# Finding an expert's tokens with one-hot matmuls over 64 or over 128 partitions

## The chip, the cores and the metric

The kernel runs on one NeuronCore of a Trainium2 chip. The metric is device time in microseconds (us) from the start to the end of one execution. The engines have short names in the profile: PE is TensorE (matmuls; PEld is its weight loads), DVE is VectorE, ACT is ScalarE, POOL is GpSimd and SP is SyncE, which here only issues transfers.

## What is computed

A vision transformer over 64 images, a memory layer, and at the end a feed-forward layer with a shared part and 16 routed experts. The change lies in the last. Each expert takes the `cap` tokens with the highest probability for it:

```python
probs = jax.nn.softmax(logits, axis=-1)
flat_probs = probs.transpose(2, 0, 1).reshape(En, T)
scores, tok_idx = jax.lax.top_k(flat_probs, cap)
toks = xf[tok_idx]
h = jax.nn.gelu(jnp.einsum('ecd,edh->ech', toks, w1) + b1[:, None, :])
y = jnp.einsum('ech,ehd->ecd', h, w2) + b2[:, None, :]
y = y * scores[..., None]
routed = jnp.zeros_like(xf).at[tok_idx.reshape(-1)].add(y.reshape(-1, Dn))
shared = jax.nn.gelu(xf @ sw1 + sb1) @ sw2 + sb2
out = (routed + shared).reshape(Bn, Sn, Dn)
```

Here there are T = 64 x 229 = 14656 tokens, 16 experts, `cap` = 916, and rows of 128 values.

## The kernel before

All of it is in `tail_phase`, the last phase, which begins at about 3066 us. The order of work on each engine is written out by hand; engines wait for each other by semaphores only, and each engine runs its instructions in order.

The shared part runs over 32 pairs of images (n = 0 to 31). For each pair PE does `up` (four f32 matmuls of 458 columns, each done in two passes, L1756), ACT the gelu, PE `down` (16 f32 products in 32 passes of 128 columns, L1768), DVE adds the result to the residual (`total_of`, L1973), and ACT sends it out. POOL adds the bias of the second layer to the residual beforehand (L1950), as far ahead as the sums allow, since it waits for the sum of pair n // 2 - 1 before it touches pair n.

Beside pairs 1 to 12 DVE searches, bit by bit, the probability above which an expert's 916 tokens lie. Beside pair 13 it forms the running count of chosen tokens. The counts go to HBM and come back in another form: a tile `run64` of 64 partitions, one for each block of 229 tokens, with 16 experts of 232 values (the running count of each token in the block, the count ahead of the block, split in two, and the block's number). SP issues these transfers in five groups of 1, 1, 2, 4 and 8 experts. `run64` lies in the memory that held the probabilities (`prob`) during the search.

Beside pairs 16 to 31 the tokens of experts 0 to 15 are found, one expert to a pair:

- `one_hot(e)` on DVE (L2057, L2060) makes from `order` (the numbers 0 to 921) and the first and last place of each block (`first`, `last`, L2051 and L2054, once to a group) a matrix of 64 partitions x 922 places, one where the place lies in the block. It is stored as bf16 in the tile `z_wide`.
- `find(e, r)` on PE (L1808), r = 0 to 3, multiplies 2 x 120 places of it with `run64` of the expert: two bf16 matmuls with 64 rows, 120 columns of weights and 232 moving columns. So each place gets the counts of its block. It goes in turn to the PSUM banks C and X.
- `tokens(e, r)` on DVE (L2068 to L2078) reads these 2 x 120 rows and works out the token of each place. A find waits until the tokens of two rounds earlier are done.

The order on PE for one pair is `up` 0-1, find 0, `up` 2-3, find 1, `down` 0-1, find 2, `down` 2-3, find 3, where the `up` is that of the next pair. On DVE it is tokens 0, tokens 1, `one_hot` of the next expert, tokens 2, `total_of`, tokens 3.

POOL gathers the rows of the found tokens from HBM (L1923, 8 indirect DMAs for each expert): first those of 13 experts. After that and when the shared part has been sent it scatters: 8 indirect DMAs that add to the output (L1934) for each expert, as soon as the expert's weighted result `y` is there (L1981 and L1984 on DVE). The gathers of the last three experts stand between the scatters, two behind each of the first twelve experts'. The expert units run on PE from n = 32 on, two to an expert: `turn_x` (transposes, L1779), `up` and `down`. Four `y` buffers tie them to the scatters.

Of the kernel before, what the change touches and what calls it, by code (L numbers as in the profile page):

```python
# [13 lines left out]
BF16 = mybir.dt.bfloat16  # L14
# [6 lines left out]
B, D, HEADS, HD = 64, 128, 8, 16  # L21
# [19 lines left out]
def wait(eng, sem, value):  # L41

    if isinstance(value, int) and value <= 0:
        return
    eng.wait_ge(sem, value)
# [1559 lines left out]
E = 16  # L1605
CAP = T // E
EH = 512
BLK = L
ROW = D + E
RUN = BLK + 3  # L1610
# [5 lines left out]
XL = 120  # L1616
SLOTS = WL + XCOLS[3] + XL
FIRST_BIT = 1
LAST_BIT = FIRST_BIT + 2 * (BITS // 5) - 1
# [4 lines left out]
def tail_phase(nc, g, A, out):  # L1624

    UNITS = 2 * E
    with ExitStack() as ctx:
        s = Sems(nc, ctx, "load_w load ew0 ew1 gel_pad eb2 bias up gelu down sum0 sum1 sent0 sent1 "
                 "r_max r_sub r_exp r_sum r_inv r_prob r_turn r_copy scored table "
                 "t_set t_cand t_pre t_count t_total t_step t_gt t_tie t_pref t_off t_need t_sel t_run t_runoff "  # L1630
                 "t_first t_rel t_start t_final save0 save1 save2 save3 save4 back0 back1 back2 back3 back4 "
                 "bounds hot found local inside placed token turned copied y done0 done1 "
                 + " ".join(f"x{e}{m}" for e in range(E) for m in range(2)))
        W = T // 8

        def sb(name, shape, dt=F32):
            return ctx.enter_context(nc.sbuf_tensor("z_" + name, shape, dt))
# [6 lines left out]
        mx, total = sb("max", [TL, 2, B]), sb("total", [TL, 2, B])  # L1644
        prob_run = sb("prob_run", [128, E * RUN // 2])
        prob = prob_run[:, 0:W]
        run64 = prob_run[0:B, :].bitcast(BF16).rearrange("p (e n) -> p e n", n=RUN)
        runx = sb("runx", [128, 8, RUN], BF16)
        wide = sb("wide", [128, 2 * W])
        gt, tie = wide[:, 0:W], wide[:, W:2 * W]  # L1650
        first, last = sb("first", [B, E]), sb("last", [B, E])
        by_eighth = wide[0:TL, 0:2 * B * E].rearrange("p (c q k e) -> p c q k e", c=2, q=8, k=8)
        run = sb("run", [128, W])
        same, ahead = sb("same", [128, 128]), sb("ahead", [128, 128])
        cand, pre = (sb(n, [128, 1], I32) for n in ("cand", "pre"))
        cnt, n_gt, need, zero = sb("cnt", [128, 1]), sb("n_gt", [128, 1]), sb("need", [128, 1]), sb("zero", [128, 1])
        before, block_no = sb("before", [128, 8]), sb("block_no", [128, 8])
        slot, order = sb("slot", [XL, 8]), sb("order", [B, SLOTS])
        hot = [gt[0:B, p * SLOTS // 2:(p + 1) * SLOTS // 2].bitcast(BF16) for p in range(2)]
        local, inside, junk = sb("local", [XL, 4]), sb("inside", [XL, 4]), sb("junk", [XL, 4, BLK])  # L1660

        old = g.h[:].rearrange("p t d -> p (t d)")
# [20 lines left out]
        save, back = [s[f"save{n}"] for n in range(5)], [s[f"back{n}"] for n in range(5)]  # L1683
        group = {e: n for n, es in enumerate(GROUPS) for e in es}

        def wait_summed(eng, pair):
            for p in range(2):
                wait(eng, summed[p], (pair - p) // 2 + 1)

        def bits_of(n):  # L1690
            if not FIRST_BIT <= n <= LAST_BIT:
                return []
            at = (n - FIRST_BIT) // 2 * 5
            return [at, at + 1, at + 2] if (n - FIRST_BIT) % 2 == 0 else [at + 3, at + 4]
# [4 lines left out]
        with nc.Block() as block:  # L1699
            @block.sync  # L1700
            def _(sp):
                for dst, src in ((sw1, "sw1"), (sb1, "sb1"), (sw2, "sw2")):
                    sp.dma_start(dst[:], A[src]).then_inc(s["load_w"], 16)
                for dst, src in ((same, "same_expert"), (sb2, "sb2"), (ahead, "ahead"), (block_no, "block_no"), (slot, "slot"),
                                 (order, "order"), (eb1, "eb1")):
                    sp.dma_start(dst[:], A[src]).then_inc(s["load"], 16)
                sp.wait_ge(s["scored"], 2)
                for c in range(2):
                    n = TL - c
                    sp.dma_start(g.table[:, D:ROW].rearrange("(b l) e -> l b e", l=L)[c * TL:c * TL + n],  # L1710
                                 g.logits[0:n, c]).then_inc(s["table"], 16)
                sp.wait_ge(s["t_final"], 3)

                def write(n):
                    for e in GROUPS[n]:
                        sp.dma_start(g.counts[e].rearrange("(k b) n -> k (b n)", k=8),
                                     runx[e::E].rearrange("p b n -> p (b n)")).then_inc(save[n], 16)

                def read(n):
                    sp.wait_ge(save[n], 16 * len(GROUPS[n]))  # L1720
                    for e in GROUPS[n]:
                        sp.dma_start(run64[:, e, :], g.counts[e]).then_inc(back[n], 16)

                write(0)
                write(1)
                write(2)
                read(0)
                write(3)
                read(1)
                read(2)  # L1730
                write(4)
                read(3)
                read(4)
                sp.wait_ge(s["up"], 4 * 23)
                sp.dma_start(eb2, A["eb2"]).then_inc(s["eb2"], 16)
                wait_summed(sp, 24)
                for e in range(E):
                    if e >= 2:
                        wait(sp, s["down"], PAIRS + 2 * e - 2)
                    sp.dma_start(ew1[e % 2], A["ew1"][e]).then_inc(ew[e % 2], 16)  # L1740
                    sp.dma_start(ew2[e % 2], A["ew2"][e]).then_inc(ew[e % 2], 16)

            @block.tensor
            def _(pe):
# [54 lines left out]
                def find(e, r, turned):  # L1799
                    n_r = 4 * e + r  # L1800
                    if r == 0:
                        wait(pe, s["t_start"], 1)
                        wait(pe, s["hot"], 2 * (e + 1))
                    wait(pe, s["token"], n_r - 1)
                    wait(pe, s["copied"], turned)
                    for t in range(2):
                        at = r // 2 * WL + XCOLS[r % 2 * 2 + t]
                        mm = nc.tensor.matmul((C, X)[r % 2][0:XL, t * 256:t * 256 + RUN], hot[e % 2][:, at:at + XL],  # L1808
                                              run64[:, e, :], start=True, stop=True)
                    mm.then_inc(s["found"], 1)  # L1810

                pe.wait_ge(s["load_w"], 48)
# [3 lines left out]
                for n in range(PAIRS + UNITS):  # L1816
                    bits, e = bits_of(n), expert_of(n)
# [94 lines left out]
            def _(pool):  # L1912
# [32 lines left out]
                                            ALU.mult).then_inc(s["scored"], 1)  # L1945
                pool.wait_ge(s["load"], 112)
                for n in range(PAIRS):
                    wait_summed(pool, n // 2 - 1)
                    h2 = g.h[0:TL, 4 * n:4 * n + 4, :]
                    nc.gpsimd.tensor_tensor(h2, h2, sb2[:].unsqueeze(1).to_broadcast([TL, 4, D]),  # L1950
                                            ALU.add).then_inc(s["bias"], 1)
# [13 lines left out]
            def _(dve):  # L1965
# [79 lines left out]
                def one_hot(e):  # L2045
                    n = group[e]
                    es = GROUPS[n]
                    if e == es[0]:
                        dve.wait_ge(back[n], 16 * len(es))
                        at = slice(es[0], es[-1] + 1)  # L2050
                        nc.vector.tensor_tensor(first[:, at], run64[:, at, BLK], run64[:, at, BLK + 2],  # L2051
                                                ALU.add).then_inc(s["bounds"], 1)
                        dve.wait_ge(s["bounds"], 2 * n + 1)
                        nc.vector.tensor_tensor(last[:, at], first[:, at], run64[:, at, BLK - 1],  # L2054
                                                ALU.add).then_inc(s["bounds"], 1)
                        dve.wait_ge(s["bounds"], 2 * n + 2)
                    nc.vector.tensor_scalar(hot[e % 2], order[:], first[:, e:e + 1], None,  # L2057
                                            ALU.is_ge).then_inc(s["hot"], 1)
                    dve.wait_ge(s["hot"], 2 * e + 1)
                    nc.vector.scalar_tensor_tensor(out=hot[e % 2], in0=order[:], scalar=last[:, e:e + 1],  # L2060
                                                   in1=hot[e % 2], op0=ALU.is_lt, op1=ALU.mult).then_inc(s["hot"], 1)
# [50 lines left out]
                for n in range(PAIRS + UNITS):  # L2112
                    bits, e = bits_of(n), expert_of(n)
# [26 lines left out]
def constants(np):  # L2140

    p = np.arange(128)
    same = (p[:, None] % E == p[None, :] % E).astype(np.float32)
    first = np.array([m * WL + c for m in range(2) for c in XCOLS])
    return {
        "same_expert": same, "ahead": same * (p[:, None] // E < p[None, :] // E).astype(np.float32),
        "slot": (first[None, :] + np.arange(XL)[:, None]).astype(np.float32),
        "order": np.repeat(np.arange(SLOTS, dtype=np.float32)[None], B, 0),
        "block_no": (p[:, None] // E * 8 + np.arange(8)[None, :]).astype(np.float32),
    }  # L2150

# [56 lines left out]
```

## Time and profile before

| | us |
|---|---|
| three runs | 3664.78, 3652.66, 3659.69 |
| median | 3659.69 |
| the profiled execution | 3660.88 |
| its span, first to last instruction | 3659.1 |
| PE busy in it | 3379.4 (92%) |
| DVE busy | 2384.5 (65%) |
| ACT busy | 2018.8 (55%) |
| POOL busy | 2279.2 (62%) |

The mean granted clock of TensorE over the span is 0.975 of full speed. The profile is of one execution. It lists for each instruction its start and its duration; matmuls are pipelined, their ends are modelled, and the distance from one start to the next says more than the duration. "Idle before" is the time for which an engine stood before an instruction, with what released it; "issue" is time for which no wait shows. The chain of the work that ended last is followed back from the last instruction, at each step to what released it or to the instruction before it on its engine.

### The profile page before, as it was taken

How to read it: one execution, taken by the hardware profiler on the slowest of the kernel's cores; microseconds unless marked ns; L12 is line 12 of the kernel's file. 1: busy time of each engine (PE TensorE's matmuls, PEld its weight loads, DVE VectorE, ACT ScalarE, POOL GpSimd, SP SyncE). 2: the span in 40 equal slices, each digit the busy share in tenths (PEclk: the TensorE clock that was granted, in tenths of full speed). 3: DMA queues.
4: the chain of work that ended last, by engine and by line, in shares of the span. 5: the costliest groups of instructions: out<-in, count | busy, mean ns of one | idle time of the engine just before them, and what ended most of it. 6: DMA issues, size and time to landing. Idle time of an engine off the chain costs nothing. (4 is left out here: it accounts for less than half of the span.)

```text
span 3659.1 us, 87958 instructions
## 1 busy us (share of the span) xinstructions
PE 3379.4 (92%) x29756; PEld 2580.2 (71%) x29756; DVE 2384.5 (65%) x6229; ACT 2018.8 (55%) x3948; POOL 2279.2 (62%) x2634
## 2 busy tenths in 40 slices
PE   7999999989999899999999999999899898999983
PEld 4577787777787677777777777777544686766762
DVE  2267777657777666777766677766698677885110
ACT  0156666656666665666665666667465464323331
POOL 0356664576666386666548666637598684377886
PEclk9999999999999999999999999999999899999997
DMA  6856675046766315766703666640111133143443
GB/s 221 271 110 127 127 132 104 9 84 127 132 129 127 60 28 105 129 127 127 131 12 61 123 128 127 130 82 1 39 33 27 54 83 58 35 105 74 68 62 32
DMA packets 456073, 342.26 MB, mean 94 GB/s; under 512 B 70659, under 2 KB 440171, under 8 KB 455595
## 3 DMA queue, kind: packets, MB, share of 16 engines
q1 hardware_dynamic: 404419, 275.69, 38.9%
q10 hardware_dynamic: 24224, 46.44, 3.9%
q0 software_dynamic: 27136, 16.42, 3.4%
q8 instruction: 159, 2.61, 0.3%
q14 instruction: 135, 1.11, 0.1%
HBM read 227.68 MB, written 109.29 MB: 92 GB/s over the span
## 5 line engine op out<-in xcount | busy, mean ns | idle before, releaser
L795 DVE TENSOR_REDUCE a_neg_max<-a_S 99x4 f32<-99x788 f32 x1024 | 1003.7, 980 | 484.9 <-PE a_S L346 481.3
L558 ACT ACTIVATE a_shared<-a_St 99x792 f32<-99x792 f32 (+1 forms) x1024 | 851.2, 831 | 637.2 <-PE a_St L363 626.0
L363 PE MATMUL a_St<-a_q_st,a_k_st 99*99 99x198 bf16 (+1 forms) x4096 | 527.8, 251 | 55.4 <-DMA a_q_st<-a_max_rows 39.1
L346 PE MATMUL a_S<-a_k_st,a_q_st 96*99 96x197 bf16 x4096 | 538.7, 254 | 39.4 <-DVE a_neg_max L795 39.4
L346 PEld LDWEIGHTS a_S<-a_k_st,a_q_st 96*99 96x99 bf16 x4096 | 390.0, 126 | 255.0 <-DVE a_neg_max L795 216.8
L382 PE MATMUL a_O<-a_shared,a_v_aug 99*32 99x198 f32 (+1 forms) x8192 | 464.8, 339 | 0.4
L363 PEld LDWEIGHTS a_St<-a_q_st,a_k_st 99*99 99x99 bf16 (+1 forms) x4096 | 390.3, 126 | 84.9 <-DMA a_q_st<-a_max_rows 48.1
L707 POOL CAST a_parts<-a_q_k 128x792 bf16<-128x792 f32 x128 | 107.8, 842 | 321.3 <-issue 281.2
L382 PEld LDWEIGHTS a_O<-a_shared,a_v_aug 99*32 99x32 f32 (+1 forms) x8192 | 247.0, 110 | 84.3 <-issue 1.8
L687 POOL CAST a_max_parts<-a_neg_max 99x32 bf16<-99x32 f32 x128 | 26.8, 210 | 406.7 <-DVE a_neg_max L795 406.7
L498 PEld LDWEIGHTS a_O<-a_w,a_shared 128*99 128x99 f32 x2048 | 243.2, 167 | 40.8 <-issue 23.1
L498 PE MATMUL a_O<-a_w,a_shared 128*99 128x128 f32 x2048 | 265.6, 273 | 0.9 <-DVE h L892 0.9
L1934 POOL DMA_INDIRECT out<-h,token x128 | 210.1, 1641 | 53.7 <-issue 36.3
L627 ACT ACTIVATE a_shared<-a_St,a_cols 128x396 f32<-128x396 f32 x256 | 148.7, 590 | 152.1 <-PE a_St L509 144.5
L709 POOL TENSOR_TENSOR a_q_k<-a_q_k,a_parts 128x792 f32<-128x792 f32 x128 | 216.2, 1689 | 10.3
L715 POOL TENSOR_TENSOR a_parts<-a_q_k,a_parts 128x792 bf16<-128x792 f32 x128 | 215.7, 1685 | 10.3
L509 PE MATMUL a_St<-a_shared,a_w 128*128 128x396 f32 x512 | 196.2, 506 | 0.0
L723 POOL TENSOR_TENSOR h<-h,a_rows 99x512 f32<-99x512 f32 x128 | 162.9, 1273 | 34.8 <-ACT a_shared L634 34.8
L1878 ACT ACTIVATE z_gel<-z_U,z_sb 128x458 f32<-128x458 f32 x128 | 81.9, 644 | 174.0 <-PE z_U L1756 165.1
L1878 ACT ACTIVATE z_gel<-z_U,z_eb 128x458 f32<-128x458 f32 x128 | 82.4, 644 | 165.0 <-PE z_U L1756 153.2
L1981 DVE TENSOR_TENSOR h<-z_O,xT 120x512 f32<-120x512 f32 x32 | 22.1, 690 | 225.3 <-DMA out<-h,token 176.6
L634 ACT ACTIVATE a_shared<-h,a_m_rstd 99x128 f32<-99x128 f32 x512 | 162.1, 390 | 3.2 <-POOL a_m_rstd L734 3.2
(271 smaller groups left out, 7312.4 us busy)
## 6 DMA issues: line engine op xcount, KB each, us to landing
a_shared<-in_x ACTq DMA_DIRECT2D x64, 594.0 KB, 5.0
spill_q<-a_parts SPq DMA_DIRECT2D x384, 99.0 KB
spill_k<-a_parts SPq DMA_DIRECT2D x384, 99.0 KB
a_k_st<-spill_k SPq DMA_DIRECT2D x128, 297.0 KB, 4.0
a_q_st<-spill_q SPq DMA_DIRECT2D x128, 297.0 KB, 6.2
a_k_st<-spill_k SPq DMA_DIRECT2D x128, 198.0 KB, 4.6
a_q_st<-spill_q SPq DMA_DIRECT2D x128, 198.0 KB, 6.7
a_k_st<-spill_k SPq DMA_DIRECT2D x128, 99.0 KB, 4.9
```

What stands on the lines that cost most here:

```text
L346: mm = nc.tensor.matmul(S[0:TC, j // 2, j % 2 * TB:j % 2 * TB + NTOK], q_st[p % 4][0:SPLIT, head, b * TB + c * TC:b * TB + (c + 1) * TC], ...
L363: mm = nc.tensor.matmul(St[0:keys, j // 2, j % 2 * TB:(j % 2 + 1) * TB], k_st[p][:, head, first:first + keys], q_st[p][:, head, b * TB:(b ...
L382: mm = nc.tensor.matmul(O[32 * j:32 * j + 32, half * TB:(half + 1) * TB], v_aug[p % 4][0:keys, 2 * b + c, half * 4 + j, :], probs[0:keys, ...
L498: mm = nc.tensor.matmul(O[0:TC, t * D:(t + 1) * D], gl[k % 2][:, h, t * TC:(t + 1) * TC], m.w2[:, h * D:(h + 1) * D], start=(h == 0), stop ...
L509: nc.tensor.matmul(St[:, h, 0:PW], m.w1[:, h * 128:(h + 1) * 128], m_yT[n % 2], start=True, stop=True).then_inc(s["m_fc1"], 1)
L558: nc.scalar.activation(probs[0:keys, u % 4, :].rearrange("p (x t) -> p x t", x=2), St[0:keys, :, 0:2 * TB], ACT.Exp).then_inc(s["probs"], 1)
L709: nc.gpsimd.tensor_tensor(q_k[:], q_k[:], parts[:, 0, :, :], ALU.subtract).then_inc(s["res"], 1)
L715: nc.gpsimd.tensor_tensor(parts[:, 2, :, :], q_k[:], parts[:, 1, :, :], ALU.subtract).then_inc(s["lo"], 1)
L723: nc.gpsimd.tensor_tensor(hp, hp, m.b2.unsqueeze(1).to_broadcast([TC, 4, D]), ALU.add).then_inc(s["m_bias"], 1)
L795: nc.vector.tensor_reduce(out.rearrange("p (x y) -> p x y", x=2), S[0:TC, :, 0:2 * TB].rearrange("p x (y t) -> p x y t", y=2)[:, :, :, 0:N ...
L1878: nc.scalar.activation(gel[n % 2][:, k, 0:WL], U[k][:, 0:WL], ACT.Gelu_apprx_tanh, bias=bias).then_inc(s["gelu"], 1)
L1934: nc.gpsimd.indirect_dma_start(out=out[:, :], out_offset=bass.IndirectOffsetOnAxis(g.token[0:n, e, k:k + 1].bitcast(U32), 0), in_=y[(2 * e ...
```

## The change

The find's matmuls contract over 128 partitions. The tile of counts is read over all 128 partitions (`runs`), with its upper 64 set to zero by a new memset on POOL, in its loop of bias adds ahead of pair 28, when DVE has read the probabilities for the last time (`t_tie`, `t_gt`). `one_hot`, `first` and `last` run over 128 partitions; `order` is 128 x 922 with -1 in its upper half, so that the one-hot is zero there. DVE waits for the memset (`t_blank`) ahead of the first one-hot of each group.

```diff
+        runs = prob_run[:].bitcast(BF16).rearrange("p (e n) -> p e n", n=RUN)
-        run64 = prob_run[0:B, :].bitcast(BF16).rearrange("p (e n) -> p e n", n=RUN)
...
-        first, last = sb("first", [B, E]), sb("last", [B, E])
+        first, last = sb("first", [128, E]), sb("last", [128, E])
...
-        slot, order = sb("slot", [XL, 8]), sb("order", [B, SLOTS])
-        hot = [gt[0:B, p * SLOTS // 2:(p + 1) * SLOTS // 2].bitcast(BF16) for p in range(2)]
+        slot, order = sb("slot", [XL, 8]), sb("order", [128, SLOTS])
+        hot = [gt[:, p * SLOTS // 2:(p + 1) * SLOTS // 2].bitcast(BF16) for p in range(2)]
...
-                        sp.dma_start(run64[:, e, :], g.counts[e]).then_inc(back[n], 16)
+                        sp.dma_start(runs[0:B, e, :], g.counts[e]).then_inc(back[n], 16)
...
                         mm = nc.tensor.matmul((C, X)[r % 2][0:XL, t * 256:t * 256 + RUN], hot[e % 2][:, at:at + XL],
-                                              run64[:, e, :], start=True, stop=True)
+                                              runs[:, e, :], start=True, stop=True)
...
                 for n in range(PAIRS):
+                    if n == 2 * LAST_BIT + 4:
+                        pool.wait_ge(s["t_tie"], 1)
+                        pool.wait_ge(s["t_gt"], 1)
+                        wait(pool, s["bias"], n)
+                        nc.gpsimd.memset(prob_run[B:128, :], 0.0).then_inc(s["t_blank"], 1)
+                        pool.wait_ge(s["t_blank"], 1)
                     wait_summed(pool, n // 2 - 1)
...
                     if e == es[0]:
+                        dve.wait_ge(s["t_blank"], 1)
                         dve.wait_ge(back[n], 16 * len(es))
                         at = slice(es[0], es[-1] + 1)
-                        nc.vector.tensor_tensor(first[:, at], run64[:, at, BLK], run64[:, at, BLK + 2],
+                        nc.vector.tensor_tensor(first[:, at], runs[:, at, BLK], runs[:, at, BLK + 2],
                                                 ALU.add).then_inc(s["bounds"], 1)
                         dve.wait_ge(s["bounds"], 2 * n + 1)
-                        nc.vector.tensor_tensor(last[:, at], first[:, at], run64[:, at, BLK - 1],
+                        nc.vector.tensor_tensor(last[:, at], first[:, at], runs[:, at, BLK - 1],
                                                 ALU.add).then_inc(s["bounds"], 1)
...
-        "order": np.repeat(np.arange(SLOTS, dtype=np.float32)[None], B, 0),
+        "order": np.concatenate([np.repeat(np.arange(SLOTS, dtype=np.float32)[None], B, 0),
+                                 np.full((128 - B, SLOTS), -1, np.float32)]),
```

## Rows read from the trace of the kernel before

**Rows 1.** The page: shares of the span by engine, in the chain that ended last.

```profile
PE 8%; POOL 4%; issue 2%; DVE 1%; DMA 1%; SPq 0%; DVEq 0%; POOLq 0%
```

**Rows 2.** Busy us of PE, PEld, DVE, ACT, POOL (x instructions), clock, DMA: stretch of gathers.

```profile
3209.60:3354.25 144.65, 141.44 (x801) 94.30 (x800) 117.56 (x494) 42.86 (x68) 113.14 (x104) 1.00 0.37 94
```

**Rows 3.** The chain that ended last: start us, us, engine, tile, line, instructions.

```profile
3222.49 1.73 PE z_U L1756 x4
...
3231.17 1.73 PE z_U L1756 x4
...
3417.95 3.08 PE z_U L1756 x8
...
3421.42 3.50 PE z_O L1768 x32
3424.92 3.09 PE z_U L1756 x8
...
3430.77 1.64 POOL out L1934
```

**Rows 4.** Waits of POOL, 3205 to the end: total us, times, longest.

```profile
POOL out L1934 <- DMA out<-h,token: 14.0, 8, 2.8
...
POOL out L1934 <- DVE h L1984: 3.4, 1, 3.4
```

**Rows 5.** Timeline of POOL: start us, us, instruction [idle before]; first, last gather; scatters.

```profile
3209.66 1.26 POOL L1923 DMA_INDIRECT h<-table,token  x1 [7.63 <-DVE token L2078]
...
3353.22 0.98 POOL L1923 DMA_INDIRECT xT<-table,token  x1 [0.30 <-issue]
3357.58 1.67 POOL L1934 DMA_INDIRECT out<-h,token  x1 [3.37 <-DVE h L1984]
...
3648.15 1.85 POOL L1934 DMA_INDIRECT out<-h,token  x1 [0.31 <-issue]
```

**Rows 6.** Timeline of PE: one find, its two matmuls.

```profile
3224.15 0.41 PE L1808 MATMUL z_C<-z_prob_run,z_wide 64*120 64x232 bf16 x2
```

**Rows 7.** Timeline of PE in the attention: bf16 matmuls of 96 and 99 rows.

```profile
1504.25 0.51 PE L346 MATMUL a_S<-a_k_st,a_q_st 96*99 96x197 bf16 x4
1504.59 0.51 PE L363 MATMUL a_St<-a_q_st,a_k_st 99*99 99x198 bf16 x4
```

**Rows 8.** Timeline of DVE through one expert: starts of rounds and of the one-hot.

```profile
3255.85 0.14 DVE L2068 TENSOR_TENSOR z_local<-z_slot,z_C 120x2 f32<-120x2 f32 x1
...
3257.82 0.15 DVE L2068 TENSOR_TENSOR z_local<-z_slot,z_X 120x2 f32<-120x2 f32 x1
...
3259.31 0.16 DVE L2068 TENSOR_TENSOR z_local<-z_slot,z_C 120x2 f32<-120x2 f32 x1
...
3261.38 0.16 DVE L2068 TENSOR_TENSOR z_local<-z_slot,z_X 120x2 f32<-120x2 f32 x1 [0.65 <-PE z_X L1808]
...
3262.72 0.68 DVE L2057 TENSOR_SCALAR z_wide<-z_order,z_first 64x922 bf16<-64x922 f32 x1
...
3264.53 0.14 DVE L2068 TENSOR_TENSOR z_local<-z_slot,z_C 120x2 f32<-120x2 f32 x1
```

**Rows 9.** Timeline of POOL and DVE: gathers beside one-hots.

```profile
3227.93 0.98 POOL L1923 DMA_INDIRECT h<-table,token  x1 [0.31 <-issue]
3228.00 0.68 DVE L2057 TENSOR_SCALAR z_wide<-z_order,z_first 64x922 bf16<-64x922 f32 x1
...
3262.24 1.28 POOL L1923 DMA_INDIRECT h<-table,token  x1 [0.30 <-issue]
3263.82 1.64 POOL L1923 DMA_INDIRECT h<-table,token  x1 [0.30 <-issue]
```

**Rows 10.** Timeline of POOL: a memset of an earlier phase; the last bias adds.

```profile
2600.80 0.86 POOL L1178 MEMSET gate_sum<- 128x916 f32 x1 [1.07 <-POOLq L109]
...
3197.07 4.95 POOL L1950 TENSOR_TENSOR h<-h,z_sb 115x512 f32<-115x512 f32 x4 [7.89 <-DVE z_ys L1973]
```

**Rows 11.** Transfers, 3071 to 3080 in 40 slices: GB/s in each.

```profile
GB/s 50 42 23 19 1 33 262 311 173 205 138 54 18 0 0 0 0 0 0 0 0 0 0 0 0 0 0 0 0 0 0 0 0 0 0 0 0 0 0 0
```

More of the change, by code:

```diff
@@ L1630, in tail_phase @@
                  "t_set t_cand t_pre t_count t_total t_step t_gt t_tie t_pref t_off t_need t_sel t_run t_runoff "
-                 "t_first t_rel t_start t_final save0 save1 save2 save3 save4 back0 back1 back2 back3 back4 "
+                 "t_first t_rel t_start t_final t_blank save0 save1 save2 save3 save4 back0 back1 back2 back3 back4 "
                  "bounds hot found local inside placed token turned copied y done0 done1 "
```

## The prediction

> **What bounds the kernel now.** I first read the chain of the work that ended last [rows 1, 3]. It runs over TensorE (PE) through the stage in which tokens are found and well into the expert units, and changes to GpSimd (POOL) at 3428-3431 us; from there scatters carry it to the end. Read alone, it says that a microsecond taken from PE in the finding stage is a microsecond of the kernel. So the second thing to read is the engine that the chain changes to, and whether it had time to spare before the change. It had none: from the first gather at 3209.66 to the end of the 104th at 3354.20, POOL issues one gather after another [rows 5], busy 113.14 of 144.65 us [rows 2], with the rest made of a 0.30 us pause behind each gather. Then it stands 3.37 us until the first weighted expert output is there (the multiplication of L1984), and from 3357.58 it issues scatters to 3650.0. In the whole time its waits are these 3.4 us and eight waits for scatters to land, 14.0 us together [rows 4]. The last scatter cannot come sooner than POOL's row of gathers and scatters lets it. So the finding stage is PE's, but the end is POOL's, and between them lie 3.37 us.
>
> **The finds on PE.** One expert takes 8.68 us now (two like steps of the chain, 3222.49 to 3231.17) [rows 3]. The same `up` and `down` without finds take 3.08 + 3.50 = 6.58 us (3417.95 and 3421.42) [rows 3]. Four finds so cost 2.10 us, 0.525 each, though each is two short bf16 matmuls of 64 rows [rows 6]. What 128 rows cost has no row of its own. The nearest: bf16 matmuls of 96 and 99 rows amid f32 work of over 64 rows. Four with 197 columns take 0.34 us from start to start (1504.25 to 1504.59), 0.085 each [rows 7]; for 232 columns 0.085 x 232 / 197 = 0.10, and a find 0.20. Bounds: 0.525 (nothing goes) and 0.20 (all that surrounds a find goes). I take 0.20, since those rows differ from the changed find in their columns and by a few rows alone. PE then needs 6.58 + 4 x 0.20 = 7.38 us for an expert.
>
> The Trainium skill, "TensorE: Matmul & The Clock Gate", section "LDWEIGHTS (loading the stationary operand)", says that the time of a weight load depends on the columns and not on the contracted rows. By that alone the find would cost 0.525 us with 128 rows too and the sum would be zero; the rows of 96 and 99 rows speak against it.
>
> **VectorE (DVE) takes over in that stage.** In one expert it passes through 3255.85 (round 2), 3257.82 (round 3), 3259.31 (round 0), 3261.38 (round 1), 3262.72 (one-hot), 3264.53 (round 2 again) [rows 8]. A round that waits for nothing takes 1.34 us (3261.38 to 3262.72). Round 0 took 2.07, so 0.73 is waiting; round 3 took 1.49, so 0.15 is. DVE's own work is 8.68 - 0.88 = 7.80 us, more than PE's 7.38. Its instructions keep their length: they go over 128 partitions in place of 64 with the same elements in each. So an expert takes 7.80 us, 0.88 less, and 16 experts 14.1 us less, at most. With half the gap left (0.36 a find: 6.58 + 1.44 = 8.02) it is still 0.66 x 16 = 10.6. PE, and with it the first expert output, is early by 10 to 14 us.
>
> **What POOL makes of it.** The scatters start when both the gathers and that output are done. The output now ends the wait, by 3.37 us; early by 10 or more, it no longer does. POOL then goes on after its usual pause, 0.30 us. Gain 3.37 - 0.3 = 3.0 to 3.1 us. The wait is gone once PE gives 3.1 / 16 = 0.19 us per expert, so the size of the gain on PE hardly matters. What is late next are the gathers.
>
> **How long the gathers take** is the number that can move. 104 at 0.98 are 102.1 us; 113.14 were measured [rows 2], so 11.0 us are stretching. It comes with the one-hot: the gathers at 3262.24 and 3263.82 take 1.28 and 1.64 instead of 0.98, 0.96 together [rows 9], and the one-hot runs from 3262.72 on [rows 8]. Fifteen one-hots fall beside gathers, before and after, so 0.73 us each on the mean, between nothing and 0.96. Now the beat: a gather and its pause take 0.98 + 0.31 = 1.29 us, six take 7.74, and 8.68 is 7.74 + 0.94: the present period fits six gathers and one such stretch. With 7.80, six fit with 0.06 to spare, or five with 7.80 - 6.45 = 1.35 of stretching. The unchanged 0.73 lies between; I take it, as six and five should alternate: two periods are 15.60, eleven gathers 14.19, so 0.70 a period. The ends: six always, 15 x 0.06 = 0.9 in place of 11.0, 10.1 us less; five always, 15 x 1.35 = 20.3, 9.3 us more.
>
> The Trainium skill, "SBUF — State Buffer", section "SBUF: two separate sides", holds that VectorE and GpSimd share a pair of ports and that whichever comes first keeps it for its whole instruction. Not as the trace has it: the gather of 3227.93 keeps its 0.98 us, and the one-hot's first half begins inside it at 3228.00 and takes its usual 0.68 [rows 9].
>
> **The rest of the change.** The zeroing of 64 x 1856 values stands on POOL ahead of the bias add of pair 28. An f32 memset of 916 values a partition took 0.86 us [rows 10], so some 1.7 for 1856. Its new waits, for DVE's last reading of the probabilities, end before one that POOL has there already, for a sum that DVE makes later; that one keeps POOL idle for 7.89 us, until its last four bias adds at 3197.07 [rows 10]. Behind it are those adds, the gathers and nothing else; it costs nothing on the path unless it takes over 7.9 us, and from the adds' end at 3202.0 to the first gather are another 7.6. What if it held up DVE, which forms the running counts meanwhile? Then the first gather would be late by at most the 1.7 us, and the end too: the cost is 0 to 1.7, and I take 0, since nothing DVE does there is shown to wait for POOL. DVE's new wait for the zeros has all one-hots and with them all finds queued behind it; it stands where DVE waits for the counts to come back, after the adds' time, so it adds nothing. The constant `order` doubles, 230.5 KB more on SP's queue, ahead of `eb1`; the loads of this stretch are down after 13 of 40 slices (3073.9), with nothing to follow until 3080 [rows 11]; at the rates shown there (up to 311 GB/s, 138 to 311 in most slices) it adds some 1 to 1.7 us, and the slack is 6.
>
> **Sum.** 3660.88 is the profiled execution's time, 1.8 over its span. 3660.88 - 3.0 = 3657.9. It lies 1.2 above the median of the three runs, so I predict 3659.69 - 3.0 = 3656.7. The three runs differ by 12 us, and 0.3% (11 us) is about what a measurement can tell from no change.
>
> **Rivals.** (a) *The beat goes well*, six gathers a period: another 10.1 us, 3646.6. It decides at a period a little over 7.80; for it, that DVE may have waits I don't see; against, that 0.06 of room is little. Chance 0.17. (b) *PE's gain goes through* as the chain of waits suggests: 14.1 us, 3645.6. Against it stands POOL without slack. 0.03. (c) *Slower*: five gathers a period. VectorE's faster beat puts the one-hot so that each stops a gather for 1.35 us: 9.3 more, 3666.0, 6.3 over the kernel before. It decides from a period under 7.74, at which six no longer fit. For it: 7.80 is worked out from rows of 0.01 us and may be 0.05 off. 0.12. (d) *Nothing goes from the finds*, the rule on weight loads: 3659.7. 0.05. (e) By the rule on the shared ports, one-hots that come first would hold a gather for their whole 1.81 us (3262.72 to the next step at 3264.53): 15 x 1.81 = 27.2, 16.2 more, 3672.9. No stretch in the trace is over 0.96. 0.02.
>
> **How the numbers follow.** The forecast has 0.61, at 3652 to 3660 with the spread of runs. The range goes down to (a) and (b) and up past (d), 3645 to 3664, and leaves out (c) and (e). Faster by over 0.3% (under 3648.7): (b) and most of (a), 0.17. Slower by over 0.3% (over 3670.7): (e) and the edge of (c), 0.03. Within: 0.80.
>
> **What would show it.** Right: the find's matmuls about 0.10 apart with no gap behind; an expert at 7.8 us, set by DVE, with PE waiting for tokens; PE's first expert work 10 to 14 us earlier; POOL's wait for L1984 gone, its first scatter about 0.3 behind the last gather. Wrong, step by step: finds still 0.5 us; PE at 7.4 us (DVE overestimated); 104 gathers in other than 144.5 us, which moves the end by just as much; a first gather later than 3209.7, which would be the memset or the loads.

## The result, and the profile after

| | before | after |
|---|---|---|
| median of ten runs of each, side by side, us | 3652.73 | 3640.44 |
| ratio to before, with its interval | | 0.9962, 0.9949 to 0.9975 |
| the profiled execution's own time | 3660.88 | 3636.79 |
| its span | 3659.1 | 3635.0 |
| first gather to the end of the 104th | 144.55 | 136.40 |
| first gather to the end of the first weighted output | 146.97 | 135.54 |
| first gather to the start of the first scatter | 147.92 | 136.71 |
| first gather to the last instruction | 449.4 | 436.9 |

The kernel is faster by 0.38% (0.25% to 0.51%), 12.3 us by the medians; 3.0 were forecast. The ten runs of the kernel before have a lower median than the three that the forecast was made against (3659.69), so of the 16.3 us between the forecast of 3656.7 and 3640.44, 7.0 are the base and 9.3 the change.

In the two spans the first gather stands at 3209.66 and at 3198.11. In the traces below this point lies anywhere from 3198 to 3217, with nearly the same work ahead of it in all but the kernel before, so it is spread between executions. All comparisons from here on are made from the first gather on: there the changed kernel is 12.5 us shorter.

The chain that ended last, shares of the span, after; it answers to [rows 1].

```profile
PE 4%; DVE 4%; POOL 4%; issue 2%; DMA 1%; SPq 0%; DVEq 0%; POOLq 0%
```

PE's share of the chain has fallen from 8% to 4%, and DVE's has risen from 1% to 4%. The timeline of PE after, through four finds (start us, us, instruction); it answers to [rows 6].

```profile
3228.45 0.38 PE L1808 MATMUL z_C<-z_prob_run,z_wide 128*120 128x232 bf16 x2 [0.45 <-DVE token L2085]
3228.67 1.71 PE L1756 MATMUL z_U<-xT,z_sw 128*128 128x458 f32 x4
3230.32 0.41 PE L1808 MATMUL z_X<-z_prob_run,z_wide 128*120 128x232 bf16 x2
3230.57 1.91 PE L1768 MATMUL z_O<-z_sw,z_gel 128*115 128x128 f32 x16
3232.32 0.36 PE L1808 MATMUL z_C<-z_prob_run,z_wide 128*120 128x232 bf16 x2
3232.52 1.91 PE L1768 MATMUL z_O<-z_sw,z_gel 128*115 128x128 f32 x16
```

The find that starts at 3232.32 is followed by the next work at 3232.52, 0.20 us later; the one at 3230.32 by work 0.25 later. The sixteen matmuls between them take 1.75 us (3230.57 to 3232.32). PE now stands 0.45 us for DVE's tokens. The timeline of DVE after, from one-hot to one-hot; it answers to [rows 8].

```profile
3240.61 0.69 DVE L2064 TENSOR_SCALAR z_wide<-z_order,z_first 128x922 bf16<-128x922 f32 x1
3241.33 1.18 DVE L2067 SCALAR_TENSOR_TENSOR z_wide<-z_order,z_last,z_wide 128x922 bf16<-128x922 f32 x1
...
3248.37 0.69 DVE L2064 TENSOR_SCALAR z_wide<-z_order,z_first 128x922 bf16<-128x922 f32 x1
```

The expert's period is 3248.37 - 3240.61 = 7.76 us, and no DVE row between them has a wait. At the first expert of the groups of 2, 4 and 8 it is 8.17 to 8.23, for the two instructions on the bounds. Now POOL: its waits from the first gather on (total us, times, longest), then its busy time in the stretch of gathers (columns as in [rows 2]), then its timeline.

```profile
POOL out L1934 <- DMA out<-h,token: 12.6, 7, 2.8
```

```profile
3198.11:3334.51 136.40, 131.12 (x818) 96.40 (x817) 117.30 (x497) 44.79 (x70) 104.56 (x104) 0.99 0.39 100
```

```profile
3177.65 1.64 POOL L1952 MEMSET z_prob_run<- 64x1856 f32 x1
3185.42 4.96 POOL L1956 TENSOR_TENSOR h<-h,z_sb 115x512 f32<-115x512 f32 x4 [6.13 <-DVE z_ys L1979]
3198.11 1.26 POOL L1923 DMA_INDIRECT h<-table,token  x1 [7.73 <-DVE token L2085]
...
3333.43 1.09 POOL L1923 DMA_INDIRECT xT<-table,token  x1 [0.30 <-issue]
3334.82 1.67 POOL L1934 DMA_INDIRECT out<-h,token  x1 [0.30 <-issue]
```

The 3.4 us of waiting for the first weighted output [rows 4] are gone, and the first scatter follows the last gather after 0.30 us. The gathers are busy for 104.56 us where it was 113.14 [rows 2], that is 1.005 each. So the first scatter is 147.92 - 136.71 = 11.2 us earlier: 3.1 from the wait, 8.15 from the row of gathers. The remaining 1.3 of the 12.5 lie in the scatters; that leg takes 300.2 us here and 296.8 to 301.8 in the other traces of this study, and I can tie its size to no edit.

The first weighted output ends 135.54 us after the first gather and the gathers end at 136.40. Two things that are almost tied can each look like the cause, and the forecast's rivals (a) and (b) would both give about this time. The experiments take them apart.

### The profile page after: what moved, and what is told of

It reads as the page before. It is cut to its first block and busy times, and to the rows that moved or that the text cites. A ratio compares the mean times of both kernels' runs of the same rounds, so it can differ in the third digit from the quotient of the medians.

```text
span 3635.0 us, 87965 instructions
## 1 busy us (share of the span) xinstructions
PE 3360.7 (92%) x29756; PEld 2576.0 (71%) x29756; DVE 2382.2 (66%) x6229; ACT 2018.7 (56%) x3948; POOL 2275.3 (63%) x2635
```

## The experiments

Theory: the find's height alone (the number of rows over which its matmuls contract) shortens PE's finds; the scatters start at the later of two ends, the row of gathers and the first output; and the row of gathers goes by the beat of one-hots (the period from one to the next). Rivals: that another part of the change gives the gain; that PE's gain simply passes through to the end; and that a one-hot stretches gathers by a fixed amount, which the change itself lowered.

### The change without the height

```diff
-                        mm = nc.tensor.matmul((C, X)[r % 2][0:XL, t * 256:t * 256 + RUN], hot[e % 2][:, at:at + XL],
-                                              runs[:, e, :], start=True, stop=True)
+                        mm = nc.tensor.matmul((C, X)[r % 2][0:XL, t * 256:t * 256 + RUN], hot[e % 2][0:64, at:at + XL],
+                                              runs[0:64, e, :], start=True, stop=True)
```

> The whole change stays (zeroed upper halves, longer order, bounds and one-hots over 128 partitions, new waits), but the find's two matmuls again contract over rows 0 to 63 alone. Theory T1 (the matmul's height alone shortens the finds, all else is free): as the kernel before: a find about 0.52 us, 8.68 us for an expert, the 104 gathers in about 144.5 us from the start of the first, the first scatter about 147.9 after it, and from the first gather to the end about 449; time ratio to the kernel before 1.000 +- 0.002. Rival (the gain comes from another part, as VectorE's one-hots over 128 partitions or the memset): as the changed kernel: 7.77 us for an expert, gathers in 136.4, end 436.9 behind the first gather, ratio 0.996.

Measured: ratio 1.0010 (0.9995 to 1.0025). Timeline of PE, waits of POOL, and the stretch of gathers of this kernel:

```profile
3236.02 0.41 PE L1808 MATMUL z_X<-z_prob_run,z_wide 64*120 64x232 bf16 x2
3236.35 2.00 PE L1768 MATMUL z_O<-z_sw,z_gel 128*115 128x128 f32 x16
3238.29 0.41 PE L1808 MATMUL z_C<-z_prob_run,z_wide 64*120 64x232 bf16 x2
```

```profile
POOL out L1934 <- DVE h L1990: 4.6, 1, 4.6
```

```profile
3200.78:3345.38 144.60, 141.40 (x794) 93.61 (x792) 118.19 (x495) 43.47 (x69) 112.81 (x104) 1.00 0.36 94
```

The find takes 0.33 us to the start of the next work, and the sixteen matmuls behind it 1.94 where they took 1.75 after the change: 0.33 + 0.19 = 0.52. Period 8.68, gathers in 144.60, end at 451.0 behind the first gather (expected about 449): everything is back to within 1.6 us of where it was. The memset, the doubled `order`, the one-hots over 128 partitions and the new waits together neither give nor cost anything that this measurement can tell from nothing; its interval leaves room for a cost of up to 0.25%, 9 us, and for a gain of 0.05%, 2 us. The gain comes from the height of the find's two matmuls.

### 96 rows

The same edit with `0:96` in place of `0:64`.

> The find's matmuls contract over 96 rows in place of 128 (64 of them hold data, the rest are zeros). Theory A (over 64 rows is what counts, as the 96-row bf16 matmuls of the attention showed): as the changed kernel: 0.20 us a find, 7.77 us for an expert, gathers in 136.4 us, end 436.9 behind the first gather, ratio 0.996. Rival B (the full 128 rows are needed, or cost goes with rows): a find of 0.3 to 0.5 us; over 0.30 the PE side (6.58 + 4 finds) passes VectorE's 7.77 and the period grows toward 8.68.

Measured: ratio 0.9962 (0.9947 to 0.9977), the changed kernel's. Timeline of PE:

```profile
3244.47 0.41 PE L1808 MATMUL z_X<-z_prob_run,z_wide 96*120 96x232 bf16 x2
3244.72 1.91 PE L1768 MATMUL z_O<-z_sw,z_gel 128*115 128x128 f32 x16
3246.47 0.36 PE L1808 MATMUL z_C<-z_prob_run,z_wide 96*120 96x232 bf16 x2
```

From this find's start to the next work is 0.25 us, as for the changed kernel's find at 3230.32, and the sixteen matmuls behind it take 1.75 as there. Period 7.77, gathers in 136.0. So 128 rows are not needed; 96 do as well. The first output came at 137.0 here, after the gathers' end, and POOL waited 1.9 us for it. In the kernel with memsets on POOL below, whose code is the changed kernel's up to there, it came at 136.6, 0.8 after the gathers' end. So the output varies by 1.1 us between executions of the same code (1.4 with this one), and which of the two ends is later in the changed kernel is by chance.

The Trainium skill, "TensorEngine Tiling (Array Packing)", section "Key Properties", says that a change of tiling mode, not of the tile alone, drains TensorE. The two runs fit that if a find of 64 rows counts as such a change and one of 96 rows does not: amid matmuls of 128 rows, a find of 64 rows costs 0.52 us and one of 96 rows 0.20 to 0.25, at the same columns. The rows of the weight loads (PEld) show part of how the time goes; first the kernel with finds of 64 rows, then the changed one:

```profile
3236.02 0.18 PEld L1808 LDWEIGHTS z_X<-z_prob_run,z_wide 64*120 64x120 bf16 x2 [0.67 <-issue]
3236.35 1.80 PEld L1768 LDWEIGHTS z_O<-z_sw,z_gel 128*115 128x115 f32 x16 [0.15 <-issue]
```

```profile
3232.21 0.24 PEld L1808 LDWEIGHTS z_C<-z_prob_run,z_wide 128*120 128x120 bf16 x2
3232.42 1.81 PEld L1768 LDWEIGHTS z_O<-z_sw,z_gel 128*115 128x115 f32 x16
```

With 64 rows, the loads of the next `down` begin 0.15 us after the find's have ended, at 3236.35, together with the first matmul that needs them. With 128 rows they begin at 3232.42, 0.10 us ahead of that matmul at 3232.52. One load of a find takes 0.13 us on the mean in all three kernels (128 to 130 ns with 64 rows, 134 to 135 with 96 and 128), so what a find of 64 rows costs more is not its load. That PE is drained at this border is not shown.

### Which end the scatters wait for

POOL's row made longer, ahead of the first scatter:

```diff
                 for e in range(AHEAD):
                     gather(e)
+                for i in range(5):
+                    nc.gpsimd.memset(run[:], 0.0).then_inc(s["pad"], 1)
+                    pool.wait_ge(s["pad"], i + 1)
```

> The changed kernel with five memsets on POOL between its last early gather and its first scatter, about 1.7 us each, 8.6 us in all; PE and VectorE keep their work. T1 (the scatters start at the later of two things, the end of POOL's row of gathers and the first weighted output; the row was shortened by 8.1 us and is the one that POOL's end follows): the first scatter goes from 136.7 to 145.4-146 us behind the first gather, the end from 436.9 to 445.5-446.2, time 8.6 to 9.2 above the changed kernel, ratio to the kernel before 0.998-0.999. T2 (PE's gain passes through; POOL has room): no change against the changed kernel, end 436.9-438 and ratio 0.996.

PE's first output made later:

```diff
+                    if n == PAIRS:
+                        wait(pe, s["token"], 4 * E)
+                        for _ in range(19):
+                            nc.tensor.matmul(C[:, 0:512], sw1[:, 0:128], sw1[:], start=True, stop=True)
```

> The changed kernel with 19 f32 matmuls of 512 columns on PE after the last find and ahead of the first unit's up, 8.1 us in all at full clock; POOL and its gathers keep their work. T1 with two limits (later of the gathers' end at 136.4 and the first weighted output at 135.6 us behind the first gather): gathers stay at 136.4; the output comes at about 143.7, the first scatter right behind it at 143.7-144.5, so the end is 7.0 to 7.8 us later: 444-444.7, ratio to the kernel before about 0.998. T1 with POOL's row alone: end 436.9, ratio 0.996. T2 (PE passes through at full): the end 8.1 later, 445.0; it differs from the first by under 1 us, so this run tells only whether the output has any slack.

This pad came out at twice its size: 0.85 us a matmul and 1.9 of waiting, 18.1 in place of 8.1. A second one has 7 matmuls:

> The changed kernel with 7 f32 matmuls of 512 columns on PE after the last find (the run with 19 took 0.85 us each, 16.15, and 1.9 us of waiting for the last token ahead of them, and moved the first weighted output from 135.5 to 154.2 us behind the first gather, 18.7). Here 7 x 0.85 + 1.9 = 7.9, with 0.6 of other work lost 8.5 at most. Theory (the scatters start at the later of the gathers' end and the first output): gathers 136.4, output at 143.4-144.0, first scatter 144.4-145.0, end 444-446, ratio to the kernel before 0.998-0.999: the same as with 8.7 us more on POOL. Rival (output has slack left, as POOL's row alone sets the end): first scatter at 136.7, ratio 0.996.

And both additions (five memsets, 19 matmuls) in one kernel:

> Both additions: five memsets on POOL between its last early gather and the first scatter (about 8.6 us) and 19 matmuls on PE ahead of the first up (about 8.1 us). If the first scatter starts at the later of two things that run side by side: at 145.4-146 us behind the first gather, as with the memsets alone, end 445.5-446.2. If one path carries both: 16.7 later, first scatter at 153.4, end 453.6.

Measured, in us behind the first gather:

| | gathers' end | first output | first scatter | last instruction | ratio to before, interval |
|---|---|---|---|---|---|
| after | 136.4 | 135.5 | 136.7 | 436.9 | 0.9962, 0.9949 to 0.9975 |
| POOL + 8.7 | 135.8, with the memsets 144.2 | 136.6 | 144.5 | 443.9 | 0.9981, 0.9970 to 0.9993 |
| PE, 7 matmuls | 136.3 | 143.7 | 144.7 | 442.7 | 0.9985, 0.9975 to 0.9994 |
| PE, 19 matmuls | 136.4 | 154.2 | 155.1 | 452.8 | 1.0011, 0.9998 to 1.0024 |
| both, 19 matmuls | 135.8, with the memsets 144.1 | 153.9 | 154.9 | 455.1 | 1.0019, 0.9997 to 1.0040 |

POOL's timeline at the first scatter: with the memsets alone, then with 7 matmuls alone, then with both.

```profile
3352.24 8.38 POOL L1962 MEMSET z_run<- 128x1832 f32 x5
3360.93 1.67 POOL L1934 DMA_INDIRECT out<-h,token  x1 [0.31 <-POOL z_run L1962]
```

```profile
3337.11 0.98 POOL L1927 DMA_INDIRECT xT<-table,token  x1 [0.30 <-issue]
3346.51 1.67 POOL L1938 DMA_INDIRECT out<-h,token  x1 [8.41 <-DVE h L1994]
```

```profile
3339.29 8.38 POOL L1966 MEMSET z_run<- 128x1832 f32 x5
3358.40 1.67 POOL L1938 DMA_INDIRECT out<-h,token  x1 [10.73 <-DVE h L1997]
```

Some 8 us on either side alone move the first scatter by 7.8 and 8.0; the two together move it no further than the larger one alone (154.9 against 155.1), where a single path would have given 153.4 with the size planned for PE, and 163 to 164 with the size that it had. (The 145.4 to 146 expected for both rested on the planned size too, and was missed.) So the scatters start at the later of two independent ends, and in the changed kernel neither has a microsecond to spare (a scatter starts 0.95 behind its output, 143.7 to 144.7, so the output would allow 136.5; the gathers allow 136.7). That "PE's gain passes through" is refuted in its plain form: PE is unchanged in the first of these kernels, and the end moved by 7.0 (expected 8.6 to 9.2, the scatters' leg being 0.8 shorter). The first of them is also the forecast's own case, gathers that end at 144 and an output long done; its ratio is 0.9981, which is 6.9 us on 3652.6, with an interval (2.6 to 11.0 us) that holds the forecast's 3.0.

### What sets the length of the row of gathers

One, two or three VectorE copies from PSUM, where the finds' products stand, in each expert, ahead of the last step of its round 0 (one of 2 x 110 columns; two of 2 x 181; three of 2 x 171), their results unused; here the one:

```diff
...
+                    if r == 0:
...
+                        nc.vector.tensor_copy(pad[:, 0, :, 0:110], bank[:, :, 0:110]).then_inc(s["fill"], 1)
...
```

> The changed kernel with one more VectorE copy per expert (220 f32 from PSUM, about 0.30 us, result unused), so an expert takes about 8.07 us with finds of 0.20. Beat theory (six gathers with their pauses are 7.72; what the period has over a whole number of gathers goes into stretching): 0.35 us a period, 15 x 0.35 = 5.2 in place of 2.4: gathers in 139-141 us; first output at 140.4. Rival (the stretching per one-hot is a property of the one-hot, 0.16 us now): gathers stay at 136.4, the first output still goes to 140.4. Forecast's assumption (0.73 per one-hot): gathers in 145.

> The changed kernel with two more VectorE copies per expert (362 f32 from PSUM each, about 0.90 us together, results unused): an expert takes about 8.67 us, the period of the kernel before, now set by VectorE with finds of 0.20 us. Beat theory: the gathers stretch as in the kernel before, 144-145.5 us for the 104; first output at 135.6 + 16 x 0.9 = 150, which then sets the first scatter: end about 450-451, ratio to the kernel before about 1.000. Rival (the stretching per one-hot fell through the change itself, not through the period): gathers stay at 136.4.

> The changed kernel with three more VectorE copies per expert (342 f32 from PSUM each, about 1.28 us together, results unused): an expert takes about 9.05 us, longer than in the kernel before; seven gathers with their pauses are 9.01. Beat theory: seven gathers fit, the stretching falls away again: 104 gathers in 134.5-137 us, less than the kernel before (144.5) in spite of the longer period. Rivals: stretching grows with what VectorE does or with the period: over 144.5; or it is constant: 136.4, which this run alone would not tell from the beat theory (the two runs with shorter copies do). The first output comes at about 156 and sets the first scatter: end about 456-457, ratio to the kernel before 1.001-1.003.

And, in the place of this one, a copy from SBUF, where `order` lies, to SBUF:

```diff
-                        nc.vector.tensor_copy(pad[:, 0, :, 0:110], bank[:, :, 0:110]).then_inc(s["fill"], 1)
+                        nc.vector.tensor_copy(pad[:, 0, :, 0:200], order[0:XL, 0:400].rearrange("p (t n) -> p t n", n=200)).then_inc(s["fill"], 1)
```

> The changed kernel with one more VectorE copy per expert in the same place as in the run with one copy from PSUM, of about the same length, but 400 f32 from SBUF to SBUF (result unused). With the copy from PSUM (0.38 us), all gathers that it fell into kept 0.98 us, the period was 8.07 and the 104 gathers took 141.0. Theory 1 (only VectorE's SBUF-to-SBUF work stops a gather, the one-hots being of that kind): gathers that begin or end beside this copy are stretched too, single gathers of 1.1 to 1.4 us that touch no one-hot appear, and the row is 0.2 to 0.4 us per copy longer where the spare time of the period doesn't take it up: 141-147. Theory 2 (only the one-hots' own forms stop a gather): all gathers beside the copy stay at 0.98, and the row goes by the period alone: 136.4 plus 15 times (period - 7.77), 141 for a period of 8.07.

A gather that nothing holds takes 0.98 us and its pause 0.30; three in a row of the third kernel, 3267.78 to 3271.64, are 3.86, so 1.287 each: six are 7.72, seven 9.01. In the table, "spare" is the period less that, and "stretch" is what the gathers from one one-hot to the next take over 0.98, summed; period, count and stretch are those of the last five periods of each row of gathers.

| | period | gathers in it | spare | stretch | 104 gathers | ratio to before, interval |
|---|---|---|---|---|---|---|
| after | 7.77 | 6 | 0.05 | 0.05 to 0.07 | 136.40 | 0.9962, 0.9949 to 0.9975 |
| one copy | 8.07 | 6 | 0.35 | 0.35 to 0.37 | 141.04 | 0.9967, 0.9949 to 0.9984 |
| SBUF copy | 8.25 | 6 | 0.53 | 0.53 to 0.55 | 142.00 | 0.9987, 0.9975 to 0.9999 |
| two copies | 8.66 | 6 | 0.94 | 0.93 to 0.95 | 144.18 | 0.9994, 0.9978 to 1.0011 |
| before | 8.68 | 6 | 0.96 | 0.96 to 0.98 | 144.55 | 1 |
| three copies | 9.04 | 7 | 0.03 | 0.03 to 0.05 | 136.03 | 1.0009, 0.9991 to 1.0027 |

Stretch of gathers in the kernels with two and with three copies (columns as in [rows 2]):

```profile
3206.02:3350.20 144.18, 128.50 (x777) 92.57 (x777) 129.18 (x525) 42.21 (x67) 112.78 (x104) 0.98 0.34 93
```

```profile
3217.08:3353.11 136.03, 117.24 (x713) 84.64 (x713) 126.29 (x500) 36.60 (x58) 104.61 (x104) 0.98 0.35 97
```

Timelines of POOL and DVE beside one one-hot: the kernel with two copies, then the one with three.

```profile
3304.28 1.26 POOL L1924 DMA_INDIRECT h<-table,token  x1 [0.30 <-issue]
3304.73 0.69 DVE L2065 TENSOR_SCALAR z_wide<-z_order,z_first 128x922 bf16<-128x922 f32 x1
...
3305.85 1.65 POOL L1924 DMA_INDIRECT xT<-table,token  x1 [0.30 <-issue]
```

```profile
3272.92 0.98 POOL L1924 DMA_INDIRECT h<-table,token  x1 [0.30 <-issue]
3273.69 0.69 DVE L2065 TENSOR_SCALAR z_wide<-z_order,z_first 128x922 bf16<-128x922 f32 x1
3274.21 1.03 POOL L1924 DMA_INDIRECT h<-table,token  x1 [0.30 <-issue]
```

The same one-hot costs 0.28 + 0.67 = 0.95 us in the first, and 0.05 in the second: the row is shorter in the kernel with the longest period. So a one-hot has no price of its own. In the settled periods a whole number of gathers falls into each, and what is left of it goes into the gathers beside the one-hot. "Fixed amount" and "grows with what VectorE does" both fall: three copies add the most VectorE work and stretch least. The periods at the start of a group of one-hots are 0.4 longer, and there the row takes up or jumps what comes to that; these, and some periods in which the count is five or seven until it has settled, make the row's whole stretch differ from 15 times the spare (with a period of 8.66, four of the first fourteen counts are seven).

With two copies the finds stay at 0.20 to 0.25 us and yet the gathers take 144.18: the period decides, not who sets it. The ratios of these kernels follow the later of the two ends again. The first outputs came at 138.9 (one copy), 144.3 (SBUF), 149.3 (two) and 154.6 (three), so POOL waited for them in all but the first, 3.2, 6.1 and 19.5 us; the ratio with two copies is therefore that of the late output, and says nothing of the gathers. That with one copy, where the row is 4.6 us longer, cannot be told from the changed kernel's. With three, the row is as short as it gets and the kernel is no faster than before, since POOL then stands those 19.5 us. The early output is needed as well as the short row.

The copies themselves. Timelines of POOL and DVE: one copy from PSUM, then the copy from SBUF at an early and at a later place.

```profile
3286.13 0.98 POOL L1924 DMA_INDIRECT h<-table,token  x1 [0.30 <-issue]
3286.67 0.38 DVE L2087 COPY z_pad<-z_C 120x220 f32<-120x220 f32 x1
3287.42 0.98 POOL L1924 DMA_INDIRECT h<-table,token  x1 [0.30 <-DVE token L2090]
```

```profile
3217.49 1.02 POOL L1924 DMA_INDIRECT h<-table,token  x1 [0.31 <-issue]
3218.03 0.37 DVE L2087 COPY z_pad<-z_order 120x400 f32<-120x400 f32 x1
...
3292.11 0.98 POOL L1924 DMA_INDIRECT h<-table,token  x1 [0.30 <-issue]
3292.72 0.56 DVE L2087 COPY z_pad<-z_order 120x400 f32<-120x400 f32 x1
```

No copy from PSUM stretched a gather: all 15 gathers that one fell into in the first kernel took 0.98 us, as did those of the other two (0.98 to 0.99). The copy from SBUF did meet the gathers, but not as theory 1 had it. Two gathers went to 1.02; from then on the copy spanned a gather's end (it starts 0.61 into a gather of 0.98) and it was the copy that took 0.20 longer, 0.56 to 0.57 against 0.37, eleven times. That lengthened the period from 8.07 to 8.25, and the row followed the period. Theory 2's sum, 136.4 + 15 x 0.48 = 143.6, is 1.6 too high.

The Trainium skill, "SBUF — State Buffer", section "SBUF: two separate sides", makes the ports that VectorE and GpSimd share an exclusive lock. As its takers it names GpSimd's instructions on one side and, on the other, VectorE's in a mode that uses two SBUF ports, or with two SBUF inputs against a GpSimd instruction that reads SBUF. That the copies from SBUF and not those from PSUM meet the gathers agrees with it (15 of 15 gathers at 0.98 beside the one; 0.04 or 0.20 us lost beside the other). That the winner keeps the pair for its whole instruction does not agree: a copy that starts inside a gather lost 0.20, not the gather's remaining 0.37.

No kernel that beats the changed one follows from this. Its row of gathers is 136.4 us where 104 x 1.287 less the last pause would be 133.5, so 2.9 us are left in it at most, and the first output would have to come earlier by as much.

## Why the prediction was wrong

Step by step, in its order:

- **What bounds.** Right. POOL's row sets the end, and the chain's PE share said more of the stage than of the kernel.
- **Finds at 0.20 us.** Right (0.20 to 0.25), and the rows of 96 and 99 were the proper neighbours: 96 rows gave the same. Rival (d) fell: finds of 64 and of 128 rows have the same columns and cost 0.52 and 0.20. The rule of the Trainium skill behind it ("TensorE: Matmul & The Clock Gate", section "LDWEIGHTS (loading the stationary operand)"), that a load's time goes by its columns, agrees with the loads' own 0.13 us at 64, 96 and 128 rows. The find's cost amid taller matmuls is more than its loads, and there the measurement decides.
- **VectorE as the new bound at 7.80 us.** Right: 7.77, with PE waiting for tokens. The one-hot's first half kept its length over 128 partitions, 0.69 us against 0.68 [rows 8].
- **The first output 10 to 14 us earlier.** Right: 146.97 - 135.54 = 11.4.
- **POOL's wait of 3.37 becomes 0.30.** Right as a step. That "the size of the gain on PE hardly matters" did not hold, as the gathers end at 136.4: the kernel with 7 matmuls has its output at 143.7, still 3.3 earlier than before, and starts its scatters 8.0 later than the changed one.
- **The memset, `order` and the waits at nothing.** Right: all of it without the height gave 1.0010. The memset took 1.64 us (1.7 estimated) and POOL still stood 6.13 us behind it. One reading was off without effect: 138 to 311 GB/s stand in five of the thirteen slices of [rows 11] that move data, not in most.
- **The gathers' stretching, "The unchanged 0.73 lies between; I take it, as six and five should alternate".** This is the step that failed. Six and five did not alternate: all 14 periods after the first hold six gathers. The stretch went from 11.0 us to 2.5 (104.56 - 102.1, which is the prediction's figure for 104 free gathers; 104 x 0.98 is 101.9), and in a settled period from 0.96-0.98 to 0.05-0.07. The prediction had the right sum in the line above, "six fit with 0.06 to spare", and its rows had the rule: in the period of 8.68, one one-hot's two gathers lost 0.96 together [rows 9], and 8.68 less six gathers is 0.96. The mean of 0.73 mixed such periods with the starts of groups, and so hid that the stretch is a remainder and not a price. Had the remainder been carried to the new period, the sum would have been 3.0 + 10.1 = 13.1, rival (a), against 12.3 measured by the medians.
- **Rival (a) at 0.17 and "0.06 of room is little".** Little room was enough: spare times of 0.05 (changed kernel) and 0.03 us (three copies) held the count at six and at seven. What would happen under 7.72 was not tried.
- **Rival (b).** Its size was near and its mechanism wrong, as the memsets on POOL show.
- **Rivals (c) and (e).** Both fell: no period of the changed kernel after the first held five gathers, and no gather of the changed kernel was longer than 1.45 us, 0.47 over its 0.98. The prediction takes the Trainium skill's rule on the shared ports without its conditions, which stand above, at the copies.
- **The base.** 7.0 of the 16.3 us between forecast and measurement. The three runs differed by 12 us, and the range of 3645 to 3664 left no room for rival (a) on a base that is 7 lower.

## What to carry to other kernels

When two engines share something periodically, do not carry a mean stall to a new period: count how many whole instructions of the one fit into a period of the other, before and after, and take the remainder. When a bound is removed, give the time of every other end that the same point waits for; here two ends came within a microsecond of each other, so a further gain on one of them alone would be worth next to nothing. A short matmul of 64 rows amid matmuls of 128 is worth padding with zeros to 96 or 128, if the rows are there for free; fewer rows than 64 were not tried.

## What the runs showed of the hardware that was not expected

- A bf16 find of 64 rows amid f32 matmuls of 128 costs 0.52 us, of 96 or 128 rows 0.20 to 0.25; PE's busy row of the find itself is nearly the same (0.41, and 0.36 to 0.41).
- The weight loads of the `down` behind a find begin 0.10 us ahead of their first matmul when the find has 128 rows, and only with it when the find has 64; a load of the find's takes 0.13 us either way.
- Indirect gathers on POOL lock their beat to VectorE's one-hots: stretches of 0.05, 0.36, 0.54, 0.94 and 0.97 us at periods of 7.77, 8.07, 8.25, 8.66 and 8.68, and 0.04 at 9.04.
- A VectorE copy from PSUM lengthened no gather that it fell into (0.98 to 0.99 us); one from SBUF that spans a gather's end took 0.56 to 0.57 us in place of 0.37, and the gather kept its 0.98 to 0.99.
- The first weighted output came 135.5 to 137.0 us behind the first gather in three kernels (changed, 96 rows, memsets on POOL) whose finds take the same time, and the leg of scatters took 296.8 to 301.8 us over all kernels; what sets either was not tried.
